# Relative attention: the two products with the distance table as 64-row halves into both banks, as one job in the sixth place of a turn

### What is the reference?

```python
q = query @ Wq + bq
k = key @ Wk + bk
v = value @ Wv + bv
rel_k = rel_k_table[_rel_idx(t, s)]              # distances clipped to -32..32
attn1 = einsum('bhqd,bhkd->bhqk', rq, rk)
attn2 = einsum('bhqd,qkd->bhqk', rq, rel_k)
attn = softmax((attn1 + attn2) / sqrt(HEAD_DIM))
w1 = einsum('bhqk,bhkd->bhqd', attn, rv)
w2 = einsum('bhqk,qkd->bhqd', attn, rel_v)
x = (w1 + w2).transpose(0, 2, 1, 3).reshape(b, t, D_MODEL)
return x @ Wo + bo
```

### What does the change do?

The two table products become one job that fills both banks. Each 128-row product is split into two products of 64 rows and 256 columns; the upper rows' results of both go into one bank and the lower rows' into the other. `r1` has no filling of its own any more. Both are now filled in the sixth place (number 5), and ScalarE empties both there, one copy after the other. Value job `v0` moves from place 5 to 7 and the denominators `den` from place 6 to 8; `den` is now an odd job and `v0` an even one. `HC` is 8, `QUAD` 4, `ND` 64, `P` 128.

```diff
--- before.py
+++ after.py
@@ -2136,10 +2136,10 @@
             return (g // 2) * HC + 2 * j + g % 2
 
         AHEAD = {"after": 2, "next": 1, "last": -1}
-        JOBS = [("after", "xT"), ("next", "k0"), ("after", "q"), ("next", "k1"), ("after", "r0"), ("next", "v0"),
-                ("last", "den"), ("after", "r1"), ("next", "v1"), ("next", "v2"), ("last", "d0"), ("last", "d1"),
+        JOBS = [("after", "xT"), ("next", "k0"), ("after", "q"), ("next", "k1"), ("after", "r0"), ("after", "r1"),
+                ("next", "v0"), ("last", "den"), ("next", "v1"), ("next", "v2"), ("last", "d0"), ("last", "d1"),
                 ("last", "w2"), ("last", "out")]
-        PLACES = [[0], [1], [2], [3], [4], [5], [6], [7], [], [8], [9], [10], [11], [12], [13], []]
+        PLACES = [[0], [1], [2], [3], [], [4, 5], [], [6], [7], [8], [9], [10], [11], [12], [13], []]
         NUMBER = {what: n for n, (_, what) in enumerate(JOBS)}
 
         def bank(what):
@@ -2276,8 +2276,9 @@
                     if h == 0 and (not isinstance(b.i, int) or b.i > 0):
 
                         act.wait_ge(s_rout, 16 * b.i)
-                    nc.scalar.copy(r_ext[:, h * HC:(h + 1) * HC, LEFT:NEAR],
-                                   bank(what)[0:S, 0:HC * ND].rearrange("p (h r) -> p h r", h=HC)).then_inc(s_job_sb[n % 2], 1)
+                    nc.scalar.copy(r_ext[:].rearrange("p (a j) n -> p a j n", j=QUAD)[:, :, 2 * h:2 * h + 2, LEFT:NEAR],
+                                   bank(what)[0:S, 0:HC * ND].rearrange("p (a j r) -> p a j r", j=2, r=ND)
+                                   ).then_inc(s_job_sb[n % 2], 1)
                 elif what in ("d0", "d1"):
                     h = int(what[1])
                     nc.scalar.copy(distT[:, h * PAIRS // 2:(h + 1) * PAIRS // 2, :], bank(what)[:, 0:PAIRS // 2 * S].rearrange(
@@ -2430,6 +2431,8 @@
                     put(t, n, what, b)
 
             def put(t, n, what, b):
+                if what == "r1":
+                    return
                 o = before(t, n, n % 2)
                 if not isinstance(o, int) or o > 0:
                     pe.wait_ge(s_job_sb[n % 2], o)
@@ -2443,10 +2446,20 @@
                     for c in range(KC):
                         for k in range(KC):
                             last = mm(two(what)[:, c, :], w["Wq"][:, k, c * P:(c + 1) * P], xT[:, k, :], k, KC)
-                elif what in ("r0", "r1"):
-                    if what == "r0":
-                        wait_emptied(pe, t, "q")
-                    last = mm(out[0:S, 0:HC * ND], qT[:, b.parity, int(what[1]), :], tabT_heads[:].rearrange("p h r -> p (h r)"), 0, 1)
+                elif what == "r0":
+                    wait_emptied(pe, t, "q")
+                    other = before(t, n + 1, (n + 1) % 2)
+                    if not isinstance(other, int) or other > 0:
+                        pe.wait_ge(s_job_sb[(n + 1) % 2], other)
+                    for c in range(KC):
+                        for i in range(2):
+                            rows = slice(i * P // 2, (i + 1) * P // 2)
+                            last = mm(ps_m[0:S, (n + i) % 2, c * 2 * QUAD * ND // 2:(c + 1) * 2 * QUAD * ND // 2],
+                                      qT[rows, b.parity, c, :],
+                                      tabT_heads[rows].rearrange("p (e j) r -> p e (j r)", e=2)[
+                                          :, :, 2 * i * ND:(2 * i + 2) * ND], 0, 1)
+                    last.then_inc(s_job, 2)
+                    return
                 elif what in ("k0", "k1"):
                     c = int(what[1])
                     if c == 0:
```

### Where does the old version spend its time?

How to read it: one execution, slowest core, us unless ns; L and a number is a source line. 1 busy time by engine, 2 the same in 40 slices (tenths; PEclk the granted TensorE clock), 3 DMA queues, 4 the chain that set the end, 5 groups by cost and what they waited for, 6 DMA issues and landing times. The chain is left out here.

```text
span 2621.8 us, 51884 instructions
## 1 busy us (share of the span) xinstructions
PE 2301.1 (88%) x17888; PEld 1838.9 (70%) x17888; DVE 1492.0 (57%) x2871; ACT 1258.9 (48%) x2706; POOL 631.1 (24%) x690
## 2 busy tenths in 40 slices
PE   8989999957999999929997999999999997893057
PEld 5769999946999999928884677677777675552045
DVE  5766666646111113228894666666666665545865
ACT  2223333321434343417874666666666664446744
POOL 1101111137344444445551112111211220000000
PEclk9999999957999999969998999999999998897579
DMA  2132222155899999940014555555555551010211
GB/s 84 38 92 69 68 68 68 46 167 181 273 345 343 343 344 345 297 135 4 0 22 104 128 137 130 130 138 129 129 140 129 132 133 46 38 57 0 73 34 38
DMA packets 375996, 339.28 MB, mean 129 GB/s; under 512 B 70226, under 2 KB 351852, under 8 KB 374636
## 3 DMA queue, kind: packets, MB, share of 16 engines
q1 hardware_dynamic: 311148, 294.61, 38.0%
q10 hardware_dynamic: 52480, 26.83, 4.1%
q0 software_dynamic: 12288, 16.79, 2.9%
HBM read 254.83 MB, written 83.37 MB: 129 GB/s over the span
## 5 line engine op out<-in xcount | busy, mean ns | idle before, releaser
L2298 ACT COPY rel_probT<-rel_ps_t 121x400 f32<-121x400 f32 x384 | 193.5, 504 | 172.6 <-PE rel_ps_t L2513 172.6
L2310 ACT ACTIVATE rel_prob<-rel_ps_s,rel_nmx 100x361 f32<-100x361 f32 x512 | 263.6, 576 | 2.1 <-DVE rel_nmx L2386 1.9
L2513 PE MATMUL rel_ps_t<-rel_ident,rel_prob 100*121 100x100 f32 x1536 | 239.6, 279 | 6.7 <-ACT rel_probT L2298 6.7
L2513 PEld LDWEIGHTS rel_ps_t<-rel_ident,rel_prob 100*121 100x121 f32 x1536 | 203.0, 186 | 58.3 <-issue 20.6
L1392 PEld LDWEIGHTS moe_ps_h<-moe_xeT,moe_w 128*128 128x128 f32 x2048 | 240.0, 193 | 5.1 <-issue 1.9
L1392 PE MATMUL moe_ps_h<-moe_xeT,moe_w 128*128 128x128 f32 x2048 | 240.6, 276 | 1.3 <-DVE moe_xeT L1552 1.3
L2386 DVE TENSOR_REDUCE rel_nmx<-rel_ps_s 100x2 f32<-100x722 f32 x256 | 232.7, 909 | 8.8
L1392 PE MATMUL moe_ps_y<-moe_w,moe_hT 128*128 128x256 f32 x1024 | 231.4, 379 | 0.0
L3027 PE MATMUL ffd_ps_y<-ffn_w_dT,ffd_oq 128*100 128x256 f32 x384 | 86.4, 387 | 139.8 <-DVE ffd_oq L2972 134.2
L1383 ACT ACTIVATE moe_hT<-moe_ps_h,moe_b 128x128 f32<-128x128 f32 x512 | 142.8, 376 | 137.1 <-PE moe_ps_h L1392 136.7
L1392 PEld LDWEIGHTS moe_ps_y<-moe_w,moe_hT 128*128 128x128 f32 x1024 | 189.6, 190 | 23.2
(11 more groups left out here) (430 smaller groups left out, 4942.9 us busy)
## 6 DMA issues: line engine op xcount, KB each, us to landing
moe_w<-in_L_ffn_w SPq DMA_DIRECT2D x128, 1024.0 KB
rel_scores<-rel_r_ext SPq DMA_DIRECT2D x32, 818.8 KB
rel_r_key<-rel_scores SPq DMA_DIRECT2D x32, 818.8 KB
rel_weights<-rel_prob ACTq DMA_DIRECT2D x128, 204.7 KB
rel_by_dist<-rel_weights SPq DMA_DIRECT2D x32, 393.8 KB
mut_ctx_nat<-in_ctx SPq DMA_DIRECT2D x32, 363.0 KB
mut_ctx_T<-in_ctxT SPq DMA_DIRECT2D x16, 722.0 KB
rel_ctx_T<-in_ctxT SPq DMA_DIRECT2D x32, 361.0 KB, 9.2
```

Source lines behind the costliest of these rows:

```text
L2298: nc.scalar.copy(probT[:, pg % 2, c], ps_pT).then_inc(s_t_sb, 1)
L2310: last = nc.scalar.activation(prob[:, t.parity, slot, :], ps_s[0:S, j, 0:L], ACT.Exp, bias=nmx[:, slot:slot + 1])
L2513: last = nc.tensor.transpose(ps_pT[:, j, :], prob[:, pt.parity, QUAD * pg + j, c * STEP:c * STEP + R], ident[0:S, 0:S])
```

### How fast was the old version?

| what | value |
|---|---|
| time, median of 3 runs | 2624.78 us (2624.6 to 2632.28) |
| the profiled execution, span | 2621.8 us |
| PE (TensorE matmul) busy | 2301.1 us, 88% |
| DVE (VectorE) busy | 1492.0 us, 57% |
| ACT (ScalarE) busy | 1258.9 us, 48% |
| one turn, from one padding copy of `r_ext` (L2249) to the next | 1699.26 to 1724.06, 24.80 us |
| ACT L2298, one copy of transposed weights, mean | 504 ns |
| ACT L2310, one head's exponentials, mean | 576 ns |
| first L2298 of the turn's second group, start | 1719.90 us |
| TensorE waiting for a row's engine in 1560 to 1960 us | 1.7 us in all |

### What did the forecast say?

The prediction took TensorE to bound the stage. Two new waits lengthen the turn by 0.2 + 1.9 = 2.1 us; about 30 full turns give 62 us, less a little: 2684 us, range 2645 to 2704 us.

### Did it help?

The kernel now needs 2.4% more time.

| | before | changed |
|---|---|---|
| time, median | 2627.04 us (4 runs, 2624.6 to 2632.28) | 2690.17 us (4 runs, 2679.91 to 2691.18) |
| ratio to before | | 1.0235, 95% interval 1.021 to 1.026 |
| profiled execution, span | 2621.8 us | 2689.5 us |
| PE busy | 2301.1 us | 2309.1 us |
| one turn, full clock, mean | 24.83 us (27 turns) | 26.57 us (22 turns) |

The kernel is slower by 63 us. A turn is measured here from one `attT` product of VectorE to the next; the means leave out the first turn and the last three. From the first of these products to the last it is 759.37 us before and 822.83 us after, 63.5 us more, so the loss lies in this stage. (The two profiled executions differ by 67.7 us; 5.3 us of that came before the first product, at 1459.84 and 1465.15 us.

The account below looks back on a forecast made before the run.

Parts of the forecast that it names:

- The 64-row halves overlap: Table products on TensorE: two 64-row halves run side by side, the pair falling from about 2 us to 1.1 us.
- What TensorE saves in the second group becomes idle time: Second group: TensorE waits for the second transposed copy behind ScalarE's two product copies; 6.8 us against 6.56 before.
- ScalarE's part: Second group, after the first transposed copy at 2.2 us: copy 0.5, two exponentials 1.1, two product copies 1.2 us.
- the next term: End of the second group: second transposed copy 0.5, then transposes 0.4 and the value job 0.9 us.
- The third group takes 6.8 us: Third group: reciprocal after both maxima frees v2's bank at 5.0 us, then 1.8 us to the next scores; 4.96 before.
- 30 turns of 2.1 us more, less a little: Whole stage: turn grows by 0.2 + 1.9 us, about 30 full turns give 62 us, a little taken off.
- The other way, 2596 us, if neither wait binds: Rival: TensorE's order holds, halved streaming counts in full, 2625 less 29 us; faster by over 0.3% had chance 0.07.

### Why was the prediction right?

The change was said to take about 0.9 us of product time off TensorE in each turn, and yet to lengthen the turn by 2.1 us, to 2684 us; measured are 1.74 us a turn and 2690.17 us, inside the range of 2645 to 2704 us. The direction and the place of the loss were right; the second group was mis-sized, and what the clock took was not foreseen.

**The main cause** is the place of the denominators. They were moved from the second group of a turn into the third. There their product costs 0.89 us of TensorE, which was busy through all of that group before, and their reciprocal, 1.40 us on VectorE behind both maxima, holds the bank that value job v2 needs, for 0.90 us more. The group grew from 4.96 to 6.75 us. With the denominators put back into the second group (which swaps their bank with that of v0) and all the rest of the change kept, the kernel took 2624.16 us, ratio to before 1.0007 (0.9985 to 1.0028). With the reciprocal replaced by a plain copy, which leaves the division out, the third group took 5.85 us and the turn fell from 26.57 to 25.66 us: so the wait is one half of the growth, and what is left of it goes with the product.

Point by point:

- *The 64-row halves overlap, the pair of products falls from about 2 us to 1.1 us.* It did: 1.11 us against 1.88 us for whole products in the same place. The 32-row score tiles in the trace before, eight instructions in 0.87 us, were the row it was inferred from.
- *What TensorE saves in the second group becomes idle time, since ScalarE's two copies stand before the transposed copy that TensorE needs.* Shown in the main: TensorE waits 1.29 us there, and with the second of the copies moved one place later the group fell from 6.51 to 6.03 us. But not all of the saving is lost: with whole products in the same place, and all else as changed, the turn was 0.43 us longer. The group was forecast at 6.8 us, 0.2 over before, and came to 6.51, no longer than before. The mis-sized term is ScalarE's part, a sum of durations of 2.8 us from the first transposed copy to the second. The starts in the trace are 1718.26, 1718.65, 1719.55 and 1720.50: 2.24 us. Each row begins about 0.1 us before the last one's end, and so do the instructions within a row (two copies of 0.59 us take 1.08). A part of the error was made up by the next term: from the second copy's start to the group's end it was 2.05 us, not 1.8.
- *The third group takes 6.8 us, since the reciprocal now follows both maxima and v2 needs its bank.* 6.75 measured, a growth of 1.79 us (the forecast's own numbers give 1.84, which it took as 1.9): v2 began 4.95 us after the scores, 5.0 forecast, and from there it was 1.80 us, as forecast. What the prediction did not say is that this wait is only half of the growth: with it gone the group still took 5.85 us, not 4.96, as the denominators' product is new work in a group without idle time.
- *30 turns of 2.1 us more, less a little.* A turn was 1.74 us longer. Between the first and the last output product of VectorE 63.5 us were lost: 27 turns at 1.74 are 47 us, the first turn 1.7. The last three turns, where the loop runs out, lost 6.6 us; the granted clock over them was 0.81 against 0.87 before. And 8 us were not foreseen at all: five turns of 28.2 us in which TensorE's granted clock fell to half for about 3 us after the 1.29 us wait. Thirty turns of 1.74 us would have given 2677 us. That the forecast came as close as 2684 is partly luck: too long a turn stood in for the clock.
- *The other way, 2596 us, if neither wait binds.* Both waits were there, 1.29 and 0.67 us in a turn, and with either one shortened the turn fell. Even with the denominators back there was no gain: the second group remained 6.52 us, as TensorE waited 0.41 us in it for ScalarE's copy of the first product.

The saving of the split products went like this. They take 0.77 us less of TensorE, and 0.43 us a turn of that shortens the turn (whole products against split ones, 25.22 and 24.79 us with the denominators back, 27.00 and 26.57 us without). Filling both banks in one place and emptying them in a row, with v0 behind them, costs 0.39 us a turn (24.83 to 25.22 us with whole products), and takes it back. Of the emptying the Trainium skill says (TensorEngine Tiling (Array Packing), PSUM Bottleneck): "Tiling speeds up TensorE but not PSUM evacuation". The trace agrees: the two copies were 1.08 us with split products and 1.08 us with whole ones.

It stays open whether the pair of products would pay in a group where ScalarE has room, as the third, where it idles 2.38 us in a row with the denominators back; no run shows it.

### What carries over to other kernels?

When a job moves in a fixed order, count the cost of all its parts in the new place: its time on the bound engine, and when the engine that empties its bank comes to it. Here a 1.4 us reciprocal cost nothing that shows where VectorE idled, and 0.9 us a turn behind the maxima. A faster product gives only a part of its saving (here 0.43 of 0.77 us) when the next step of its engine waits for copies that stand in another engine's order; read that engine's starts, not the sum of its durations. A copy that is moved later to relieve one wait holds its bank for longer, so look first at which job fills that bank next: with the denominators back, moving the second product's copy later cost 17 us, since v0 then waited 0.44 us for its bank.

### What did the runs show of the hardware?

- Two 64-row products of 256 columns side by side in the array, twice, took 1.11 us; two 128-row products of 512 columns took 1.88 us in the same place. Half of that would be 0.94 us, so the overlap is not quite full.
- The granted clock can fall right behind a short wait of TensorE. In the changed kernel the wait of 1.29 us was followed by a granted clock of 0.5 for some 3 us in five turns, 1.6 us each; value job v0 took 1.95 instead of 1.05 us and the scores 1.43 instead of 0.87. With a plain copy in place of the reciprocal, where that wait is also 1.29 us, there were six such turns. Where the second product's copy came one place later (a wait of 0.81 us), and with whole products (1.23 us), one profiled execution each showed none before the loop runs out. The run of the changed kernel that took 2679.91 us had a mean granted clock of 0.931, the three of 2689.5 to 2691.2 us had 0.926 to 0.928. That the wait causes the fall is not shown: most turns have the same wait and no fall, and with the denominators back, where the longest wait in the group is 0.41 us, two executions of ten had a mean granted clock of 0.924 and 0.925 and took 2640 and 2635 us. What picks the turns was not isolated. The two levels are as the Trainium skill has them (TensorE: Matmul & The Clock Gate, Part 1: The HAM clock gate), 1.2 and 2.4 GHz. The windows of a microsecond in this trace agree: they read 0.50 and 1.00, and between these only where the clock changes.
- A reciprocal of 128 rows by 200 columns out of a bank took VectorE 1.40 us, a plain copy of the same 0.35 us, a quarter of it.
